# Distance between scores and values in a causal attention kernel: three rounds or two

## What was changed

The constant LAG becomes 2, and the special case of the first ten rounds goes away: values are issued two rounds behind the scores in all of attention. LAG is also used in the order of the ring of banks, in the number of rounds of the loops, and in the estimate of when a `prob` slot is free, so the ring's and the slots' assignment follow it.

```diff
-        LAG = 3
+        LAG = 2
         SUMS = {0: "DDPD", 1: "CDDDDCDD", 2: "CDDDCDDDDCDD", 3: "CDDDCDDDCDDDDCDD"}
...
-        RAMP = 9
-
         def values_at(b):
 
-            if b <= RAMP:
-                return [b - 2] if b >= 2 else []
-            return [b - LAG] if b > RAMP + 1 else []
+            return [b - LAG] if b >= LAG else []
```

## The program it belongs to

```python
xn = layernorm(x)
q = (xn @ Wq).reshape(b, t, KV=4, G=4, D=32);  k, v = (xn @ Wk), (xn @ Wv)   # (b, t, KV, D)
scores = einsum('bqhgd,bkhd->bhgqk', q, k) / sqrt(D), causal
y = einsum('bhgqk,bkhd->bqhgd', softmax(scores), v)
s = y.reshape(b, t, 512) @ Wo
g = silu(xn @ W.T + bias + top-2 gated low-rank experts(xn))
out = x + s * g
```

## The kernel as it stood

| | before |
|---|---|
| median of 3 runs | 520.17 us (518.07 to 521.07) |
| profiled execution: time, span | 521.31 us, 519.8 us |
| busy: TensorE (PE) | 498.5 us, 96% |
| busy: VectorE (DVE) | 347.1 us, 67% |
| busy: ScalarE (ACT) | 341.2 us, 66% |
| busy: GpSimd (POOL) | 128.3 us, 25% |
| chain that ended last, by engine | PE 68%, DVE 14%, ACT 7%, DMA 6% |

### Its profile

How to read it: one execution, slowest core, us unless ns; L and a number is a source line. 1 busy time by engine, 2 the same in 40 slices (tenths; PEclk the granted TensorE clock), 3 DMA queues, 4 the chain that set the end, 5 groups by cost and what they waited for, 6 DMA issues and landing times.

```text
span 519.8 us, 11046 instructions
## 1 busy us (share of the span) xinstructions
PE 498.5 (96%) x4462; PEld 282.7 (54%) x4462; DVE 347.1 (67%) x456; ACT 341.2 (66%) x582; POOL 128.3 (25%) x129
## 2 busy tenths in 40 slices
PE   7999999999999999999999998999999999969996
PEld 7787888888885433333433333343333333317885
DVE  6566375284244579697768796677896787965554
ACT  3532242332415989898988996898997898981320
POOL 1570000000202230314232213322133213054440
PEclk9899999999999999999999999999999999998999
DMA  7890230420594377369665567855675353763542
GB/s 233 314 338 8 95 109 1 136 65 1 181 213 140 54 153 162 62 132 195 120 130 122 102 131 161 147 108 112 122 151 122 61 98 59 130 165 122 182 164 100
DMA packets 32036, 67.60 MB, mean 130 GB/s; under 512 B 3825, under 2 KB 10993, under 8 KB 30449
## 3 DMA queue, kind: packets, MB, share of 16 engines
q1 hardware_dynamic: 23920, 44.87, 29.2%
q0 software_dynamic: 8064, 22.02, 24.5%
HBM read 29.92 MB, written 14.94 MB: 86 GB/s over the span
## 4 chain that ended last, share of the span: by engine, by line
PE 68%; DVE 14%; ACT 7%; DMA 6%; POOL 2%; issue 2%; SPq 0%; DVEq 0%; ACTq 0%
PE banks L808 15%; PE banks L885 15%; DVE acc L1172 11%; PE banks L740 11%; PE banks L757 10%; PE banks L937 9%; ACT prob L669 6%; DMA prob<-prob 5%; PE banks L905 3%; PE banks L710 2%; DMA g_all<-in_wq 2%; POOL y_s0l L588 1%; PE banks L900 1%; PE banks L726 1%; DVE meanvar L987 1%
## 5 line engine op out<-in xcount | busy, mean ns | idle before, releaser
L669 ACT ACTIVATE prob<-banks 128x512 f32<-128x512 f32 (+3 forms) x432 | 262.9, 791 | 33.5 <-PE banks L808 33.5
L1172 DVE TENSOR_TENSOR acc<-acc,prob 128x2048 f32<-128x2048 f32 (+2 forms) x88 | 164.0, 1864 | 11.4 <-POOL prob L574 1.2
L885 PE MATMUL banks<-prob,v_all 128*32 128x512 f32 (+3 forms) x1280 | 146.2, 539 | 0.2 <-POOL prob L574 0.2
L808 PEld LDWEIGHTS banks<-q_stack,k_stack 32*128 32x128 f32 x1920 | 80.8, 183 | 113.0 <-ACT prob L669 91.9
L808 PE MATMUL banks<-q_stack,k_stack 32*128 32x512 f32 (+3 forms) x1920 | 141.7, 390 | 0.5 <-ACT prob L669 0.4
L574 POOL TENSOR_SCALAR_AFFINE_SELECT prob<-prob 128x512 f32<-128x512 f32 x64 | 56.9, 908 | 148.3 <-ACT prob L669 148.3
L1172 DVE TENSOR_TENSOR acc<-prob 128x2048 f32<-128x2048 f32 (+1 forms) x16 | 34.5, 2158 | 31.4 <-ACT prob L669 31.4
L885 PEld LDWEIGHTS banks<-prob,v_all 128*32 128x32 f32 x1280 | 27.1, 108 | 50.1 <-ACT prob L669 36.2
L565 POOL DMA_DIRECT2D prob<-prob x24 | 25.9, 1078 | 83.8 <-ACT prob L669 54.6
L1179 DVE STREAM_TRANSPOSE sumT<-banks 128x512 f32<-128x512 f32 x16 | 11.5, 717 | 23.9 <-PE banks L905 23.9
L1204 DVE TENSOR_TENSOR o_st<-banks,g_all 128x512 f32<-128x512 f32 x16 | 11.1, 692 | 23.0 <-PE banks L937 23.0
(11 more groups left out here) (145 smaller groups left out, 609.6 us busy)
## 6 DMA issues: line engine op xcount, KB each, us to landing
prob<-prob POOLq DMA_DIRECT2D x12, 1024.0 KB, 8.0
prob<-prob POOLq DMA_DIRECT2D x12, 768.0 KB, 7.2
k_stack<-k_scr SPq DMA_DIRECT2D x64, 128.0 KB, 5.6
q_stack<-q_scr SPq DMA_DIRECT2D x32, 256.0 KB, 5.7
x_re<-in_x SPq DMA_DIRECT2D x4, 1024.0 KB, 6.4
out<-o_st SPq DMA_DIRECT2D x16, 256.0 KB, 2.0
x_all<-in_x SPq DMA_DIRECT2D x3, 1024.0 KB, 14.0
x_all<-in_x SPq DMA_DIRECT2D x4, 256.0 KB, 3.6
```

The lines of the kernel that those rows point to most:

```text
L669: a(prob[slot_of[m]][:, g0:g1, c:TB], banks[:, b:b + g1 - g0, c:TB], ACT.Exp, scale=SCALE).then_inc(S["exp_done"], 1)
L808: return mm_(to, k_stack[rows, k_slot, s, col:col + P], q_stack[rows, q_slot, m, q0:TB], start=start, stop=stop, skip_group_check=True)
L885: last = mm_(y_bank[g * D:(g + 1) * D, q0:TB], v_all[:, i, h * D:(h + 1) * D], p[:, g, c0:c0 + TB - q0], start=(i == 0), stop=last_of_unit(k))
L1172: v.tensor_tensor(to[:, :, q0:TB], before[:, :, q0:TB], p[:, :, c0:c0 + TB - q0], ALU.add).then_inc(S["added"], 1)
```

## Expected

The prediction took TensorE and ScalarE as full inside units and VectorE's additions and DMA sums as bounding their ends; eleven units by 1.9 us, 20.9 us, less a tenth, added 19 us, giving 539 us, range 527 to 546.

## Timing with the edit

Change in run time: +4.4%.

| | before | after |
|---|---|---|
| median | 520.62 us (518.07 to 521.49, 4 runs) | 543.2 us (542.21 to 544.38, 4 runs) |
| span of the profiled execution | 519.8 us | 542.8 us |
| busy: TensorE / ScalarE / VectorE | 498.5 / 341.2 / 347.1 us | 505.0 / 342.5 / 348.9 us |

The kernel became slower: ratio 1.0443 (95% interval 1.04 to 1.0486), 22.6 us. In the code after, the values stand in L881, the scores in L804, the exponential in L665, the additions in L1168, and the sums in L896 (DMA sums) and L901 (`acc`).

What follows compares the result with a forecast made beforehand.

Steps and rivals of the forecast that it cites:

- TensorE and ScalarE are full inside a unit: Inside a unit: both engines full, a round taking about 1.9 us, 0.97 us of scores and 1.06 us of values.
- the sums met VectorE's end with no slack: At a unit's end: VectorE's last addition ends at 209.06 us and the next sums start at 209.11 us.
- a loop grows by one round: From sums to sums: one round must be done after the sums, ahead of the next fifth exponential, adding 1.9 us.
- the units with j = 0 lose nothing: Units with j = 0: short and not starting with step 1, so left out of the eleven units charged 1.9 us.
- all four units with j = 3 lose a round: Units with j = 3: counted among the eleven charged 1.9 us each, with a tenth off overall for units with slack.
- The strongest way to the other side: At unit ends: VectorE normalises and starts earlier, sums keep up, 1 us of values saved, giving 519 us; chance of faster 0.04.
- main term: Loops from sums to sums: eleven units by 1.9 us are 20.9 us, less a tenth for slack, leaving 19 us.

## Afterwards

### Why the kernel became slower, and where the prediction was right or wrong

The main cause: the sums that end a unit (one key/value head and one block j of 512 queries) stand one round earlier in TensorE's order, but VectorE's additions, which they wait for, don't end earlier. VectorE starts the additions of a unit with j > 0 only after the exponential of the fifth round, the first one behind the tiles on the diagonal. After the change one more group of scores and one more of values stand behind the sums and ahead of that round's scores, so VectorE's first addition starts 7.69 us behind the sums instead of 5.97 us, and the loop from sums to sums grows from 15.29 to 16.99 us for j = 1 and from 22.86 to 24.54 us for j = 2. That the place of the sums does this was shown by moving it alone. In the kernel before, with the values left three rounds behind and only the sums one round earlier, the time rose to 557.06 us; with the values two rounds behind and the sums back at their old place, it fell from 543.2 to 529.52 us. The loss grows with the work that stands behind the sums: one group of values more, with the sums put ahead of the last round's values in the kernel before, gave 6.84 us to the first addition, loops of 15.93 and 23.71 us, and a time of 536.47 us.

When VectorE was relieved of one addition in each unit with j > 0 after the change, the time fell by 15.8 us, from 543.2 to 527.37 us; the same relief before the change was worth 4.9 us. So about 10.9 of the 22.6 us hang on VectorE's end. The rest is spread over units that end on GpSimd's mask or on DMAs, falls of TensorE's clock, and the values two rounds behind.

The Trainium skill, page "Trainium Architecture — The Big Picture", section "Inside one NeuronCore", says that each engine has its own instruction stream and that engines meet only through semaphores. The trace agrees: while TensorE stands 1.39 us at the sums, ScalarE waits 2.79 us for the next scores, which stand behind the sums:

```profile
213.53 1.58 ACT L665 ACTIVATE prob<-banks 128x384 f32<-128x384 f32 x3 [2.79 <-PE banks L804]
```

Point by point:

- That TensorE and ScalarE are full inside a unit and that the sums met VectorE's end with no slack was right. TensorE's waits at the sums for VectorE and DMA grew from 8.8 to 22.2 us.
- That a loop grows by one round was right, its size a little too large: 1.9 us was forecast, and 1.68 to 1.75 us came in the units with j = 1 and 2 without a fall of the clock. The extra scores and values behind the sums took 1.72 us (212.63 to 214.35 us after), less than a round in the middle of a unit, 1.9 us.
- That the units with j = 0 lose nothing, since they don't start with step 1, was wrong: the forecast put this term at nothing, and their loop grew from 6.49 to 7.38 us. The same mechanism works there by another path. Before the change the unit's last scores stood ahead of the sums of the unit before it (236.27 us, the sums at 239.02 us); after it they stand behind those sums (244.26 us, the sums at 243.27 us), and the mask behind their exponential ends last, at 249.81 us. Taking an addition from the other units left this loop at 7.38 us. The timeline after (the last scores, GpSimd's mask, VectorE's addition, the last values, the sums):

```profile
244.26 0.92 PE L804 MATMUL banks<-q_stack,k_stack 32*128 32x256 f32 x24
...
246.93 2.88 POOL L570 TENSOR_SCALAR_AFFINE_SELECT prob<-prob 128x512 f32<-128x512 f32 x2 [3.22 <-ACT prob L665]
...
249.90 0.69 DVE L1168 TENSOR_TENSOR acc<-acc,prob 128x512 f32<-128x512 f32 x1 [0.58 <-POOL prob L570]
...
249.96 0.43 PE L881 MATMUL banks<-prob,v_all 128*32 128x128 f32 x8 [0.58 <-POOL prob L570]
...
250.65 0.16 PEld L901 LDWEIGHTS banks<-acc,ones 128*32 128x32 f32 x8 [0.31 <-DVE acc L1168]
```

- That all four units with j = 3 lose a round held for the first two (1.73 and 1.75 us; in the second some 0.4 us of it is the lower clock during its DMA sums, 1.30 against 0.86 us from their start to the next), less for the third (1.24 us), and was wrong for the last: its loop grew by 0.23 us (31.50 to 31.73). It ends on the DMA sums in both kernels, which TensorE awaited 4.34 us before and 2.20 us after. The first of this unit's three DMA sums was issued later behind the sums ahead of it, 6.55 us (463.53 - 456.98) instead of 4.83 us (439.01 - 434.18). But from that issue to the sums that wait for the third it took 23.50 us (487.03 - 463.53) instead of 25.81 us (464.82 - 439.01). Why these DMAs were faster after the change stays open.
- The fall of TensorE's clock was not foreseen. Loops with a fall took 25.70 and 25.73 us for j = 2 against 24.21 and 24.54 us without, and 8.46 us for j = 0 against 7.38 us: about 4 us in all (1.5, 1.5 and 1.1).
- The strongest way to the other side, that VectorE starts earlier and the sums keep up, did not happen: the additions start later.

The sum by loops, after minus before: j = 1, three units by 1.7 us, 5.1; j = 2, four by 1.7 us, 6.9; j = 3, 5.0; j = 0, three by 0.9 us, 2.7; the clock, 4. That is 23.7 us between the first and the last sums, and the span grew by 23.0 us. The forecast of 539 us was right in its main term: it put 19 us on the eleven units with j > 0, and they came to 17.0 us. That the total came within 4.2 us owes something to luck: the term that was 2 us too large partly stood for two that were left out, the units with j = 0 and the clock, 6.7 us together.

The change combines two moves. Values two rounds behind, with the sums where they least hold up the loop, still took 528.87 us: with closer values, one group of values more falls between the sums and the fifth round. With the sums behind the next values instead, the values wait up to 1.2 us for the copy of their one bank, and the time is 529.52 us. So of the 22.6 us some 14 go with the place of the sums, and 8 to 9 stay with values two rounds behind in both orders that were tried; whether a third order would bring them back was not tried. The two moves don't simply add up: with the values left three rounds behind, the same move of the sums cost 36 us.

### What to carry to other kernels

When an engine that works in order stands at a wait, count its instructions between that wait and the one that starts the producer of the next such wait: they are part of the loop, while the work ahead of the wait cost nothing here as long as the wait came later. Bringing a consumer forward gains nothing when its producer has no slack, and each piece of work that slips behind the wait is paid once per loop. A buffer with a single copy (here the bank of the values) is a second such loop, and appeared here as soon as the first one was moved out of the way.

### What the hardware showed that was not expected

The waits at the sums were short, yet the clock fell. At 184.11 us the sums had waited 1.25 us for DMA and at 185.93 us another 0.75 us for VectorE, and the granted clock was 0.50 from 186 to 189 us, the lower of the two levels (1.2 GHz), where it was 1.00 before the change. The timeline after, at that place:

```profile
184.11 1.07 PE L896 MATMUL banks<-prob,ones 128*32 128x512 f32 x8 [1.25 <-DMA prob<-prob]
...
185.93 1.94 PE L901 MATMUL banks<-acc,ones 128*32 128x512 f32 x8 [0.75 <-DVE acc L1168]
```

The Trainium skill, page "TensorE: Matmul & The Clock Gate", section "What's actually happening", says that the clock is gated by how busy the engine has been recently. The trace agrees: TensorE was busy 4.00 of the 6 us up to 186 us after the change, and 6.00 of 6 us before it. Not every such wait was followed by a fall: the sums at 432.44 us waited 2.21 us, and the clock stayed at 1.00. Where the clock falls, a wait on TensorE costs more than its own length: here 1.1 to 1.5 us beyond the longer loop.
